# Haar transform moved whole to GpSimd in a fused wavelet and convolution kernel

## The edit

GpSimd makes both Haar steps and the border rows in `rows`, and `haar` of VectorE is gone. The horizontal step, one instruction on VectorE, is a scaling and an addition on GpSimd; the border rows, recomputed before, are now copied from rows in the padded tile between the halves of the lanes. The semaphores between the two engines for this go, drains of GpSimd's own stand in their place. Of `lv` only one half holds the vertical result. A pair's taps start as soon as the position behind it is there (`ROWS_BEFORE`). All tables of order are new; the number of loads and their size stay, and `LOADS_AT` places some one step earlier or later.

```diff
-UNITS = (B_ORDER[0:8] + A_ORDER[0:4] + C_ORDER[0:4] + A_ORDER[4:5] + C_ORDER[4:7] + A_ORDER[5:7] + C_ORDER[7:8] +
-    A_ORDER[7:8] + D_ORDER[0:8])
+UNITS = (B_ORDER[0:8] + A_ORDER[0:4] + C_ORDER[0:4] + A_ORDER[4:5] + C_ORDER[4:7] + A_ORDER[5:8] + D_ORDER[0:2] +
+    C_ORDER[7:8] + D_ORDER[2:8])
...
-LOADS_AT = [2, 2, 2, 2, 2, 2, 2, 2, 2, 2, 2, 2, 2, 2, 2, 2, 2, 2, 2, 2, 2, 2, 2, 2, 2, 2, 2, 2, 2, 2, 2, 2]
-V_BEFORE = [4, 6, 8, 8]
+LOADS_AT = [2, 2, 2, 2, 2, 2, 2, 3, 1, 2, 1, 3, 2, 2, 2, 3, 1, 2, 2, 2, 2, 2, 2, 3, 1, 2, 2, 2, 2, 1, 3, 2]
+
+ROWS_BEFORE = [3, 5, 7, 8]
...
-                pool.wait_ge(haar_done, N * POS + max(min(2 * pb + 3, POS), (V_BEFORE[pb] - 1) // 2 * 2 + 1))
                 pool.sem_inc(pair_begun, 1)
                 acc = u[:, pb % URING, :, :]
                 for tap in range(9):
                     dy, dx = tap // 3, tap % 3
                     c = cpad[:, pb % CRING, dy:dy + BROWS, dx:dx + QW]
                     dst = acc if tap == 0 else prod
-                    if tap:
-                        pool.drain()
+                    pool.drain()
                     pool.tensor_scalar(dst, c, taps[:, tap:tap + 1], 0.0, ALU.mult, ALU.add).then_inc(prod_done, 1)
                     if tap:
-                        pool.wait_ge(prod_done, N * PRODUCTS + (V_BEFORE[pb] + 9 * pb + tap + 1 - 9 * PAIRS))
-                        last = pool.tensor_tensor(acc, acc, prod, ALU.add)
-                last.then_inc(conv_done, 1)
+                        pool.wait_ge(prod_done, N * (9 * PAIRS) + (9 * pb + tap + 1 - 9 * PAIRS))
+                        pool.tensor_tensor(acc, acc, prod, ALU.add)
...
-            def vertical(N, wrap, q, first):
+            def rows(N, wrap, q):
+
 
                 src = chunk_of(0, q, wrap).rearrange("p (i a w) -> p a i w", a=2, w=WIDTH)
-                l = lv[:, q % 2, :, :]
+                l = lv[:, 1, :, :]
+                pairs = l.rearrange("p i (j b) -> p b i j", b=2)
+                pb, row = q // 2, QROWS * (q % 2)
                 pool.wait_ge(x_in[0][q], there(0, N))
-                if not first or q >= 2:
-                    pool.wait_ge(haar_done, N * POS + (q - 1))
+
+                if isinstance(N, int) and N == 0 and q % 2 == 1 and 1 < q < POS - 1:
+                    pool.wait_ge(conv_done, pb)
+                if isinstance(N, int) and N == 1 and q < 2:
+                    pool.wait_ge(conv_done, PAIRS - 1 + q)
                 pool.sem_inc(pair_begun, 1)
-                if not first and (q in V_BEFORE or q == 0):
+                pool.drain()
+                pool.tensor_scalar(l, src[:, 1], sign_v, 0.0, ALU.mult, ALU.add)
+                pool.drain()
+                pool.tensor_tensor(l, l, src[:, 0], ALU.add)
+
+                if q == 0:
+                    pool.memset(cpad[:, 0, 0, 1:QW + 1], 0.0)
+                if q == POS - 2:
+                    pool.memset(cpad[:, (PAIRS - 1) % CRING, BROWS + 1, 1:QW + 1], 0.0)
+                own = cpad[:, pb % CRING, 1 + row:1 + row + QROWS, 1:QW + 1]
+                pool.drain()
+                pool.tensor_scalar(own, pairs[:, 1], sign_h, 0.0, ALU.mult, ALU.add)
+                pool.drain()
+                last = pool.tensor_tensor(own, own, pairs[:, 0], ALU.add)
+
+                def border(to, pair, at, of, i):
                     pool.drain()
-                pool.tensor_scalar(l, src[:, 1], sign_v, 0.0, ALU.mult, ALU.add).then_inc(prod_done, 1)
-                pool.wait_ge(prod_done, q + 1 if first else N * PRODUCTS + (q + 1 + 9 * sum(v <= q for v in V_BEFORE) - 9 * PAIRS))
-                pool.tensor_tensor(l, l, src[:, 0], ALU.add).then_inc(lv_done, 1)
+                    return pool.tensor_copy(cpad[to, pair % CRING, at, 1:QW + 1], cpad[of, pb % CRING, 1 + row + i, 1:QW + 1])
+
+                if q % 2 == 0:
+                    last = border(low, pb, BROWS + 1, high, 0)
+                    if pb > 0:
+                        last = border(high, pb - 1, BROWS + 1, low, 0)
+                else:
+                    last = border(high, pb, 0, low, QROWS - 1)
+                    if pb < PAIRS - 1:
+                        last = border(low, pb + 1, 0, high, QROWS - 1)
+                if isinstance(N, int) and N == 0:
+                    last.then_inc(haar_done, 1)
...
-            def haar(N, q, first):
-
-                dve.wait_ge(lv_done, N * POS + (q + 1))
-                pairs = lv[:, q % 2, :, :].rearrange("p i (j b) -> p b i j", b=2)
-                pb, row = q // 2, QROWS * (q % 2)
-
-                def across(to, of, pb, row, i, rows):
-                    return dve.scalar_tensor_tensor(out=cpad[to, pb % CRING, row:row + rows, 1:QW + 1],
-                                                    in0=pairs[of, 1, i:i + rows, :], scalar=sign_h[of, :],
-                                                    in1=pairs[of, 0, i:i + rows, :], op0=ALU.mult, op1=ALU.add)
-
-
-                if q < 2:
-                    if not first:
-                        dve.wait_ge(conv_done, N * PAIRS + (q - 1) if q else N * PAIRS - 1)
-                elif q % 2 == 1 and q < POS - 1:
-                    dve.wait_ge(conv_done, N * PAIRS + pb)
-                if q == 0:
-                    dve.memset(cpad[low, 0, 0, 1:QW + 1], 0.0)
-                if q == POS - 1:
-                    dve.memset(cpad[high, (PAIRS - 1) % CRING, BROWS + 1, 1:QW + 1], 0.0)
-                last = across(both, both, pb, 1 + row, 0, QROWS)
-                if q % 2 == 0:
-                    last = across(low, high, pb, BROWS + 1, 0, 1)
-                    if pb > 0:
-                        last = across(high, low, pb - 1, BROWS + 1, 0, 1)
-                else:
-                    last = across(high, low, pb, 0, QROWS - 1, 1)
-                    if pb < PAIRS - 1:
-                        last = across(low, high, pb + 1, 0, QROWS - 1, 1)
-                last.then_inc(haar_done, 1)
...
```

More of the change, by code:

```diff
@@ L77 @@
 A_ORDER, B_ORDER = [(0, q) for q in range(POS)], [(1, q) for q in range(POS)]
-UNITS = (B_ORDER[0:8] + A_ORDER[0:4] + C_ORDER[0:4] + A_ORDER[4:5] + C_ORDER[4:7] + A_ORDER[5:7] + C_ORDER[7:8] +
-    A_ORDER[7:8] + D_ORDER[0:8])
+UNITS = (B_ORDER[0:8] + A_ORDER[0:4] + C_ORDER[0:4] + A_ORDER[4:5] + C_ORDER[4:7] + A_ORDER[5:8] + D_ORDER[0:2] +
+    C_ORDER[7:8] + D_ORDER[2:8])
 NU = GROUPS * POS
[L82 to L90, removed]
+FIRST_LOADS = (A_ORDER[0:1] + B_ORDER[0:3] + A_ORDER[1:3] + B_ORDER[3:5] + A_ORDER[3:4] + B_ORDER[5:6] +
+    A_ORDER[4:6] + B_ORDER[6:7] + A_ORDER[6:8] + B_ORDER[7:8])
+SIZES_AT = 22
+EXP_AT = 28
+WEIGHTS_AT = 28
+EDGES_AT = {5: [0], 7: [1], 8: [2], 19: [3]}
 EVENTS = {3: 0, 10: 2, 21: 3, 27: 4, 29: 1, 31: 5}
 TURN = {0: 1, 2: 2, 3: 3, 1: 4}
-STATS_AT = {(4, 3): 0, (12, 1): 2, (22, 0): 3, (27, 3): 4, (30, 3): 1}
+STATS_AT = {(4, 3): 0, (12, 2): 2, (22, 1): 3, (27, 3): 4, (30, 1): 1}
 BEGIN = [(0, 0), (0, 1), (0, 2), (1, 0), (1, 1), (1, 2), (0, 3), (1, 3)]
@@ L100 @@
 BIAS_AT = 5
[L102 to L115, removed]
-BN_B_NEXT = {25: [0], 27: [1, 2, 3], 28: [4, 5], 29: [6, 7]}
-UNITS_0 = (B_ORDER[0:4] + A_ORDER[0:3] + B_ORDER[4:5] + A_ORDER[3:4] + B_ORDER[5:6] + C_ORDER[0:2] + B_ORDER[6:8] +
-    C_ORDER[2:3] + A_ORDER[4:6] + C_ORDER[3:5] + A_ORDER[6:7] + C_ORDER[5:8] + A_ORDER[7:8] + D_ORDER[0:8])
@@ L120 @@
[L120 to L126, removed]
+OUT_DVE = {1: [1], 5: [5], 8: [8], 12: [13], 15: [15], 16: [16], 18: [18], 19: [19], 26: [25], 30: [30]}
@@ new lines @@
+OUT_ACT = {1: [0], 2: [2], 3: [3], 4: [4], 6: [6], 8: [7], 10: [9, 10], 11: [11, 12], 14: [14], 18: [17], 21: [20],
+    22: [21, 22], 25: [23, 24], 27: [26], 28: [27, 28], 30: [29]}
+SQ_AT = {2: [0, 1, 2], 4: [3, 4], 6: [5], 7: [6], 10: [7, 8], 11: [9], 13: [10, 11], 14: [12], 16: [13, 14],
+    19: [15, 16, 17, 18], 20: [19], 22: [20], 23: [21], 27: [22, 23, 24], 28: [25, 26], 30: [27, 28, 29, 30],
+    31: [31]}
+BN_A = {1: [4], 2: [5, 6, 7]}
+BN_C = {4: [0], 5: [1], 7: [2], 10: [3, 4, 5, 6, 7]}
@@ new lines @@
+BN_D = {14: [0, 1, 2], 15: [3], 17: [4], 18: [5, 6], 20: [7]}
+BN_A_NEXT = {25: [0, 1], 31: [2, 3]}
+BN_B_NEXT = {25: [0], 27: [1, 2, 3], 28: [4, 5], 29: [6, 7]}
+UNITS_0 = (B_ORDER[0:7] + A_ORDER[0:2] + B_ORDER[7:8] + A_ORDER[2:3] + C_ORDER[0:4] + A_ORDER[3:4] + C_ORDER[4:5] +
+    A_ORDER[4:6] + D_ORDER[0:1] + C_ORDER[5:7] + D_ORDER[1:2] + A_ORDER[6:8] + C_ORDER[7:8] + D_ORDER[2:8])
+EVENTS_0 = {3: 0, 9: 2, 17: 3, 27: 4, 29: 1, 31: 5}
+STATS_AT_0 = {(9, 1): 0, (11, 3): 2, (15, 1): 3, (23, 0): 4, (28, 2): 1}
@@ L127 @@
+SQ_AT_0 = {8: [0], 10: [1, 2], 13: [3], 14: [4], 16: [5, 6, 7], 18: [8, 9, 10, 11, 12], 19: [13, 14], 20: [15],
+    21: [16], 23: [17, 18, 19], 25: [20, 21], 26: [22], 27: [23, 24], 28: [25, 26], 30: [27, 28, 29], 31: [30, 31]}
+BN_A_0 = {}
 BN_C_0 = {}
 BN_D_0 = {}
[L129 to L133, removed]
+BN_A_NEXT_0 = {18: [0], 25: [1], 31: [2, 3]}
@@ L134 @@
+BN_B_NEXT_0 = {8: [0], 10: [1], 12: [2], 14: [3, 4], 17: [5], 18: [6], 20: [7]}
```

(31 more changed lines are left out.)

## What the kernel has to compute

```python
# layer 0: x = x + silu(bn(wavelet(groupnorm(x))))
def _haar_forward(x):
    xe, xo = x[:, :, 0::2, :], x[:, :, 1::2, :]
    l, h = xe + xo, xe - xo
    ll = (l[..., 0::2] + l[..., 1::2]) * 0.5   # lh: l, minus; hl: h, plus; hh: h, minus
    ...
# 64 of the 256 channels: 16 each take ll, lh, hl, hh, then a depthwise 3x3 (1x3, 3x1)
# convolution and the inverse transform; the other 192 channels pass
y = concatenate([p_ll, p_lh, p_hl, p_hh, xp])
return silu(y * scale + shift)
# layer 1: x = x + W @ groupnorm(x) over the channels
W = softplus(P) * mask + EPS * eye
return einsum('oi,bihw->bohw', W, x)
```

## Where the time went without the edit

| | |
|---|---|
| median of 3 executions | 2163.78 us (2158.97 to 2165.5) |
| the profiled execution | 2158.34 us, span 2156.6 us |
| mean granted clock of TensorE | 0.968 of full speed |
| TensorE busy | 1945.8 us (90%) |
| VectorE busy | 1856.5 us (86%) |
| ScalarE busy | 1724.9 us (80%) |
| GpSimd busy | 1309.4 us (61%) |
| moved between memory and chip | 539.80 MB, mean 250 GB/s |

### One profiled run, no edit

One profiled execution on the slowest core, in us unless ns is written; L12 is line 12 of the kernel. 1 busy time (PEld: TensorE's weight loads), 2 busy tenths in 40 slices (PEclk: granted clock), 3 DMA queues, 4 the chain that ended last, 5 costly groups with the idle time before them and its releaser, 6 DMA issues.

```text
span 2156.6 us, 29670 instructions
## 1 busy us (share of the span) xinstructions
PE 1945.8 (90%) x8776; PEld 865.2 (40%) x8776; DVE 1856.5 (86%) x4347; ACT 1724.9 (80%) x2441; POOL 1309.4 (61%) x1492
## 2 busy tenths in 40 slices
PE   4739899898999989898998989989898998989999
PEld 2314344343434434343443434444343443434444
DVE  8888999989899998989999899999999999998500
ACT  4979879797887979788787878878797897978833
POOL 2248577675866767586676848757685875768000
PEclk9869999999999999999999999999999999999999
DMA  8318788687877878687786878878787887877344
GB/s 331 154 45 295 256 266 287 218 294 236 299 256 264 288 229 298 231 295 256 259 287 226 292 244 285 281 241 281 239 292 254 275 286 237 289 240 264 127 156 156
DMA packets 280931, 539.80 MB, mean 250 GB/s; under 512 B 23872, under 2 KB 24768, under 8 KB 280768
## 3 DMA queue, kind: packets, MB, share of 16 engines
q1 hardware_dynamic: 280768, 537.90, 74.5%
HBM read 269.37 MB, written 268.44 MB: 249 GB/s over the span
## 4 chain that ended last, share of the span: by engine, by line
DVE 38%; PE 17%; ACT 10%; issue 8%; POOLq 8%; DMA 7%; POOL 4%; DVEq 1%; SPq 1%; ACTq 0%
PE mm L387 17%; DVE bnst L733 12%; DVE xs L830 10%; POOLq L605 6%; DMA out_x<-stage 6%; POOL lv L606 4%; DVE stage L838 3%; ACT junk L498 3%; ACT silu L532 3%; ACT stage L474 3%; DVE cpad L744 3%; DVE sm L685 2%; ACT silu L529 1%; DMA xs<-in_x 1%; DVE lhs L887 1%
## 5 line engine op out<-in xcount | busy, mean ns | idle before, releaser
L387 PE MATMUL mm<-xs,lhs 64*128 64x512 f32 x8192 | 1841.3, 602 | 90.7 <-ACT stage L474 52.4
L387 PEld LDWEIGHTS mm<-xs,lhs 64*128 64x128 f32 x8192 | 792.8, 190 | 1055.1 <-issue 887.1
L830 DVE SCALAR_TENSOR_TENSOR xs<-xs,silu 128x1024 f32<-128x1024 f32 x512 | 617.8, 1214 | 82.2 <-ACT silu L529 38.5
L609 POOL TENSOR_TENSOR u<-u,lv 128x512 f32<-128x512 f32 x480 | 610.6, 1272 | 40.1
L733 DVE BATCH_NORM_STATS2 bnst<-xs 128x6 f32<-128x512 f32 x992 | 611.7, 679 | 4.0 <-DMA xs<-in_x 3.5
L498 ACT ACTIVATE junk<-xs 128x1024 bf16<-128x1024 f32 x512 | 538.2, 1051 | 82.6 <-DVE xs L830 60.3
L474 ACT ACTIVATE stage<-mm,bias 128x1024 f32<-128x1024 f32 x377 | 416.4, 1105 | 229.6 <-PE mm L387 184.6
L532 ACT ACTIVATE silu<-xs,pas_b,pas_s 128x1024 f32<-128x1024 f32 x384 | 454.8, 1198 | 65.1 <-DVE pas_b L823 33.7
L606 POOL TENSOR_SCALAR lv<-cpad,cn 128x512 f32<-128x512 f32 x480 | 332.6, 693 | 83.3 <-issue 83.3
L640 POOL TENSOR_SCALAR lv<-xs,cn 128x512 f32<-128x512 f32 x128 | 89.2, 697 | 398.1 <-DMA xs<-in_x 203.4
L529 ACT ACTIVATE silu<-u,acts 128x256 f32<-128x256 f32 x480 | 242.8, 555 | 6.1 <-POOL u L616 5.1
(11 more groups left out here) (83 smaller groups left out, 516.4 us busy)
## 6 DMA issues: line engine op xcount, KB each, us to landing
out_x<-stage SPq DMA_DIRECT2D x512, 512.0 KB, 4.2
xs<-in_x SPq DMA_DIRECT2D x928, 256.0 KB, 4.5
xs<-in_x SPq DMA_DIRECT2D x48, 512.0 KB, 11.7
stage<-in_P_t SPq DMA_DIRECT2D x1, 256.0 KB, 15.5
stage<-in_mask_t SPq DMA_DIRECT2D x1, 256.0 KB, 13.5
stage<-in_eye_t SPq DMA_DIRECT2D x1, 256.0 KB, 12.8
cn<-in_params SPq DMA_DIRECT2D x1, 143.0 KB, 2.3
```

Of the source, the lines that this page charges most:

```text
L387: last = pe.matmul(mm[m][:, bank * HALF:(bank + 1) * HALF], lhs[lanes, g, out_columns(g, m)], xs[lanes, slot(g, q, wrap), h * HALF:(h + 1) ...
L609: last = pool.tensor_tensor(acc, acc, prod, ALU.add)
L830: dve.scalar_tensor_tensor(out=x1, in0=x1, scalar=1.0, in1=silu[:, (i % 2) * CHUNK:(i % 2 + 1) * CHUNK], op0=ALU.mult, op1=ALU.add, accum_ ...
```

## Measured

Change in run time: +3.7%.

The changed kernel takes 2242.65 us (median of 4 executions, 2238.73 to 2246.62), the kernel before 2164.64 us in the same comparison (2158.97 to 2166.99). The ratio is 1.0369, 95% interval 1.0351 to 1.0388: the change costs 78 us. The profiled execution of after has a span of 2244.8 us, 88.2 us more than the 2156.6 us of before.

A forecast was written before the change was run, and what follows sets the result against it. No engine alone was taken to set the period of about 128 us: the chain changes between engines and loads. A quarter of VectorE's 8.2 us relief, 2 us per image, gave 2164 less 30, about 2134 us, range 2092 to 2188.

The forecast's parts named there:

- VectorE loses 8.2 us per image: Lines 744 and 755 to 757 leave VectorE, which falls from about 118 to 110 us per image.
- GpSimd gets some 19 us per image, 117 us in all: Horizontal steps, border copies and drains add about 2.4 us per position on GpSimd, to some 117 of 128 us.
- Its idle time for loads can hold part of that: GpSimd's waits for loads, 14 us per image, were to take in part of the added 19 us.
- A quarter of the relief, 2 us per image, comes back: Of VectorE's 8.2 us per image only 2 us shorten the period, as TensorE and GpSimd lie close behind.
- The opening stays: The kernel's opening, like the last image where only TensorE works, was to keep its time.
- The strongest way to the other side: GpSimd's added 19 us exceed the 7 us of wait removed; 2 us per image reach the chain: 2194 us; slower 0.29.
- the 7 us of wait: GpSimd's wait for VectorE's Haar step, 28.0 us in four images, was to go, 7 us per image.

## Looking back

### Why the prediction was wrong

The main cause: half of the moved work lies in the one stretch of GpSimd that sets the period. That stretch is part of a circle: a load of position 4 of group A lands, GpSimd works through positions 4 to 7, their taps and the edges, SiLU of position 6 and the units behind it follow, and with them TensorE's last products of the image, which free the slot for the next load of position 4. From the landed load to GpSimd's last edges it took 76.0 us before and takes 79.9 us now, SiLU waits for it (5.1 us between 200 and 2000 us before, 79.5 us now), and the period grew from 126.7 to 131.9 us. With the moved work left out for positions 4 to 7, behind that load, the kernel took 2161.43 us, as much as the one before; with the same amount left out for positions 0 to 3, ahead of it, it took 2228.82 us. With 5.2 us per image of idle repetitions added on GpSimd behind that load, the kernel before took 2267.55 us, 104 us more, with GpSimd busy for 61% of the span. Of the 88 us by which the profiled span grew, 76 lie in the periods and 12 in the opening.

- *VectorE loses 8.2 us per image.* The removed groups sum to that. Only 104 us of it shows in VectorE's busy time (6.5 us per image), in part because the new tables gave VectorE 15 more of TensorE's results to empty (150 instead of 135).
- *GpSimd gets some 19 us per image, 117 us in all.* Right: the rows of one position now take 4.55 us, drains counted, and 2.0 us before, so about 20 us. The horizontal step cost more than estimated (0.50 and 0.74 us against 0.35 and 0.64), a border copy less (0.23 us against 0.3). On VectorE the same step was one instruction of 0.475 us. The Trainium skill, GPSIMD Engine Reference, section 4.1 (Engine selection), sends elementwise work on a tile to VectorE and calls GpSimd about twice as slow for two inputs; here an addition of 128x256 took 0.74 us on GpSimd, 1.6 times the 0.475 us of the fused step on VectorE, and scaling and addition together 2.6 times; VectorE ran no such addition by itself.
- *Its idle time for loads can hold part of that.* This is the step that failed. The idle time stands ahead of the load, the work of positions 4 to 7 behind it, and the next such load depends on that work through SiLU, the units and TensorE, so that work could not go into it: 196.4 us of such waits before, 195.2 us with the change, between 200 and 2000 us. Only the work of positions 0 to 3, some 10 us, stands on the side of that idle time, and it mostly took the room of the 6.9 us of waits for VectorE's Haar step that stood there too. The stretch behind the load grew by only 3.9 us, not by the 10 us of four positions, because it had held 6.0 us of waits, most of them for the Haar step, that the change took away.
- *A quarter of the relief, 2 us per image, comes back.* Too much, and the added work was set off against it as nothing. With VectorE relieved alone, by 4.7 us per image, the kernel took 2146.79 us, 17 us less, 1 us per period. The share of a quarter came out about right (1 of 4.7 us), but that it did so because TensorE and GpSimd lie close behind in busy time is not shown: GpSimd then waited for SiLU to read `u` (32.6 us between 200 and 2000 us, 6.8 us before) where it had waited for VectorE. With the added work the period became 5 us longer, not 2 us shorter.
- *The opening stays.* It did not: the first product starts 12.3 us later. With the tables of before and the whole move it started at 144.3 us, where the kernel before starts at 143.1 us, so the new tables cost 11 of these 12.3 us.
- *The strongest way to the other side: the added work lies behind the late loads and ahead of SiLU, 2 us per image.* This named the mechanism. Its size was off, 5.1 us per period instead of 2, and the 12.3 us of the opening were missing; its 2194 us even lay outside the stated range, which ended at 2188. Its terms were misplaced as well: only half of the added work lies behind the load, and the 7 us of wait set against it lay ahead of the load, where 6.0 us of other waits stood behind it. The trace of before held the sign: the chain already ran through GpSimd's taps into SiLU at 1110.78, and SiLU had waited for GpSimd's edges there, in nearly every period and for 0.6 us at most, so nothing that made GpSimd later would find room.

The Trainium skill, Perfetto Trace Analysis, section Identifying the Most-Contended Engine, says to find the engine with the highest occupancy, with TensorE judged by other measures than the time its matmuls are busy, and to work on that one first. For the relief of VectorE, at 92% in a steady stretch, this case agrees weakly: 17 us for 4.7 us per image. For the cost it does not: 5.2 us of work per image on GpSimd, the least busy of the four engines at 61%, cost 104 us. Its section Optimization Strategy says to find the gaps of the engine chosen and what blocks it there; read for ScalarE, that leads from SiLU's wait to GpSimd's edges.

### What to carry to other kernels

Idle time of an engine is room only for work on the same side of the wait. Before moving work to an engine that is 61% busy, follow one period of the chain around: from the event that it waits for to its last result that others wait for, and from there back to the next such event. If each step on that way starts when the one before it has ended, work added behind the wait is paid once per period, less the waits inside the stretch that the change takes away, and work ahead of it is nearly free (here some 10 us per image cost 0.8 us per period). A short wait that recurs in nearly every period, as SiLU's of 0.6 us at most, points to such a link without room. Where the stretch must grow, a later place in the order for its consumer can help: with SiLU of position 6 one unit later the changed kernel took 2179.54 us, 63 us less. The same order was not tried on the kernel before.

### What the runs showed that was not expected

- Equal amounts of work on GpSimd, 9 to 10 us per image by estimate, were worth 14 us ahead of its wait for the load and 81 us behind it, over fifteen images.
- A delay in the circle can cost more than its length: 5.2 us of work added to the kernel before made the period 7.2 us longer (126.7 to 133.9 us), 1.8 us of it outside GpSimd's stretch. Why the rest grows is open.
- Tables of order that put other work between the first image's units cost 10 to 13 us before the first product in the changed kernel and in its three variants with the same opening (the first product starts at 153.0 to 156.2 us against 143.1 us); which entry does it was not tried.
